# One flamingo block on one core: second scores half a slot behind the first, weights made ternary before they are transposed, steps of the engines in another order

### Which function is being tuned?

```python
# x: (8, 128, 256) f32, ctx: (8, 128, 64), weights 1024x256, 1024x256, 256x1024
def bit_linear(x, w, b):
    scale_x = 127.0 / clip(max(abs(x), axis=-1), 1e-5)
    x_dq = clip(round(x * scale_x), -128, 127) / scale_x
    gamma_w = clip(mean(abs(w)), 1e-5)
    w_dq = clip(round(w / gamma_w), -1, 1) * gamma_w      # ternary
    return einsum('bsd,hd->bsh', x_dq, w_dq) + b
# attention: 32 query heads, 8 kv heads of width 8; the context is both key and value
x = x + tanh(g_xattn) * softmax_attention(layernorm(x), ctx, ctx)
h = silu(bit_linear(layernorm(x), gate_w, gate_b)) * bit_linear(layernorm(x), val_w, val_b)
x = x + tanh(g_ffn) * bit_linear(h, out_w, out_b)
```

### What does the change do?

The second scores of a batch start half a slot earlier (place 4 of slot k+1), both halves of the values fall into one slot, and everything from the first feed-forward product on starts a slot earlier, so that there are 19 slots. The weights are rounded where they lie (the first two by VectorE, the third by GpSimd), ScalarE takes the sign of (rounded minus magic number) into bf16, TensorE transposes that in bf16 in six units, and VectorE copies each from PSUM. The split of the later keys moves on GpSimd behind the split of batch 2's queries, their transposes to slots 1 and 2. The norm behind the attention is done a slot earlier, except that of the last batch. ScalarE copies both banks of batch 1's transposed queries. The orders of steps on VectorE and GpSimd change accordingly.

```diff
-    UP, DOWN = B + 2, B + 4
+    UP, DOWN = B + 1, B + 3
+    OFF = KV // 2
...
-    WR = 2
+    WR = NB // 2
...
-    WC = 4
-    K_BANK = (4, 5, 6, 4)
-    SUM_AT = {(0, 3): 0, (1, 2): 1, (2, 1): 2}
+    RH = HID * E // P // 2
+    K_BANK = (4, 6, 6, 6)
+    KEYS_AT = {(1, 2): 1, (1, 3): 2, (2, 0): 3}
+    SUM_AT = {(0, 2): 0, (0, 3): 1, (1, 0): 2}
+    SIGN_AT = {(1, 3): 0, (2, 2): 1, (3, 1): 2}
...
+            return n if 0 <= n < B - 1 else B - 1 if n == B else None
...
-        w_at = {(1, 3): 0, (1, 5): 1, (1, 6): 2, (1, 7): 3, (2, 3): 4, (2, 4): 5, (2, 6): 6, (3, 0): 7, (3, 4): 8,
-                (3, 6): 9, (4, 4): 10, (4, 6): 11}
-        gamma_at = {(1, 0): 0, (2, 0): 1, (2, 7): 2}
+        w_at = {(2, 5): 0, (2, 7): 1, (3, 5): 2, (3, 7): 3, (4, 5): 4, (5, 5): 5}
+        gamma_at = {(0, 7): 0, (1, 2): 1, (1, 6): 2}
         for k in range(SLOTS):
             at = [None] * 8
             if k == 4:
-                at[1] = ("bias", 0)
+                at[2] = ("bias", 0)
             if 1 <= k <= B:
-                at[2] = ("max", k - 1)
-            if 6 <= k < B + 6:
-                at[4] = ("xq", k - 6)
+                at[1] = ("max", k - 1)
+            if x_batch(k - 5) is not None:
+                at[2] = ("xq", x_batch(k - 5))
...
+        def scores_at(k, u):
+
+            n = KV * (k - 1) + u - OFF
+            return (n // KV, n % KV) if 0 <= n < KV * B else None
...
+            def round_out(half):
+
+                cols = slice(half * RH, (half + 1) * RH)
+                pool.wait_ge(wgam_step, 6)
+                nc.gpsimd.tensor_scalar(w_sb[2][:, cols], w_sb[2][:, cols], w_gam[:, 2, 2:3], MAGIC,
+                                        ALU.mult, ALU.add).then_inc(o_rounded, 1)
+
+            norm1_scales(0, 0)
+            norm1_scales(0, 1)
             for i in range(5):
                 split_q(1, i)
-            for i in range(4):
-                split_k_rest(i)
-            norm1_scales(2, 0)
-            norm1_scales(2, 1)
+            norm1_scales(1, 0)
+            norm1_scales(1, 1)
...
+                x_b = x_batch(k - 4)
+                if 0 <= t < B - 1:
                     quantise_hidden(t, 0)
                     quantise_hidden(t, 1)
-                if 5 <= k < B + 5:
-                    quantise_x(k - 5, 0)
-                if 4 <= k <= UP:
-                    norm2(k - 4, 0)
-                if 5 <= k < B + 5:
-                    quantise_x(k - 5, 1)
-                if t == 0:
-                    quantise_hidden(0, 0)
-                    quantise_hidden(0, 1)
-                if UP < k < B + 4:
-                    norm2(k - 4, 0)
-                if 4 <= k < B + 4:
-                    norm2(k - 4, 1)
                 if k + 2 < B:
                     split_q(k + 2, 0)
                     split_q(k + 2, 1)
-                if 4 <= k < B + 4:
-                    norm2(k - 4, 2)
+                if x_b is not None:
+                    quantise_x(x_b, 0)
                 if k + 2 < B:
-                    for i in range(2, 5):
-                        split_q(k + 2, i)
-                        if i - 2 < len(units):
-                            ternary(units[i - 2])
-                if k == 1:
+                    split_q(k + 2, 2)
+                if x_b is not None:
+                    quantise_x(x_b, 1)
+                if k + 2 < B:
+                    split_q(k + 2, 3)
+                    split_q(k + 2, 4)
+                if k == 0:
+                    for i in range(4):
+                        split_k_rest(i)
                     value_tiles()
                 if group:
                     norm1_scales(group, 0)
                     norm1_scales(group, 1)
+                if k == 2:
+                    round_out(0)
+                    round_out(1)
                 if 3 <= k < B + 3:
                     attend(k - 3, 0)
                     attend(k - 3, 1)
-                for n in units[3:]:
-                    ternary(n)
+                if x_batch(k - 3) is not None:
+                    for i in range(3):
+                        norm2(x_batch(k - 3), i)
...
+            def sign_weights(i):
+
+                if i < 2:
+                    act.wait_ge(w_rounded, i + 1)
+                else:
+                    act.wait_ge(o_rounded, 2)
+                nc.scalar.activation(w_tern[i][:], w_sb[i][:], ACT.Sign, bias=neg_magic[:]).then_inc(w_signed, 1)
...
+                if b == 1:
+                    act.wait_ge(q_tr, 2 * b + 2)
+                    nc.scalar.activation(q_stack[:, b, QH:QCOLS], ps[:, 2 * (fill_no["q", b, 0] % 2) + 1, :].bitcast(BF16),
+                                         ACT.Copy).then_inc(q_late, 1)
...
-                    if k == 1 and p < 3:
-                        keys(p + 1)
+                    if (k, p) in KEYS_AT:
+                        keys(KEYS_AT[k, p])
                     if (k, p) in SUM_AT:
                         sum_weights(SUM_AT[k, p])
-                    if UP <= k < UP + B and p % 2 == 0:
+                    if (k, p) in SIGN_AT:
+                        sign_weights(SIGN_AT[k, p])
+                    if UP <= k < UP + B and p % 2 == 1:
                         silu(2 * (k - UP) + p // 2)
-                    b = k - 3
-                    if 0 <= b < B and p == 0:
+                    b = k - 2
+                    if 0 <= b < B and p == 3:
                         act.wait_ge(pv_full, 2 * b + 2)
                         if b == 0:
                             act.wait_ge(w_summed, 3)
                         nc.scalar.activation(oT[:, b % 2, :], ps[:, 6, :], ACT.Copy).then_inc(oT_done, 1)
-                    if 0 <= b < B and p == 1:
+                    b = k - 3
...
-            def clip_weights(n):
-
-                dve.wait_ge(misc_free, turn_no[("w", n)] + 1)
-                if n >= WC:
-                    dve.wait_ge(w_done, n - WC + 1)
-                nc.vector.tensor_scalar(w_clip[:, n % WC, :], w_round[:, n % 2, :], MAGIC - 1, MAGIC + 1,
-                                        ALU.max, ALU.min).then_inc(w_clipped, 1)
+            def move_weights(n):
+
+                which, r = n // WU, n % WU * WR
+                dve.wait_ge(misc_full, turn_no[("w", n)] + 1)
+                if which == 2:
+                    dst = outT[:, r:r + WR, :].rearrange("p r d -> p (r d)")
+                    src = misc_b
+                else:
+                    dst = gvT[:, which, :, r:r + WR, :].rearrange("p c r h -> p c (r h)")
+                    src = misc_b.rearrange("p (c n) -> p c n", c=KC)
+                nc.vector.tensor_copy(dst, src).then_inc(w_done, 1)
+
+            def round_weights(i):
+
+                dve.wait_ge(wgam_step, 2 * (i + 1))
+                nc.vector.tensor_scalar(w_sb[i][:], w_sb[i][:], w_gam[:, 2, i:i + 1], MAGIC, ALU.mult, ALU.add).then_inc(w_rounded, 1)
...
+                if 3 <= k < B + 3:
+                    denominators(k - 3)
+                if 1 <= k < B - 1:
                     queries(k + 1)
-                x_scales(k - 5, 7)
+                if k == 3:
+                    bias_parts(1)
+                x_scales(x_b, 4)
+                if pair:
+                    stats1_of(2 * pair, 0)
+                    stats1_of(2 * pair, 1)
+                x_scales(x_b, 5)
+                if k < B:
+                    row_max(k, 2)
+                weights_step(k, 2)
+                if k == 1:
+                    round_weights(1)
+                if k == 3:
+                    bias_parts(2)
+                x_scales(x_b, 6)
+                if x_batch(k - 3) is not None:
+                    stats2_of(x_batch(k - 3), 0)
                 if pair:
                     stats1_of(2 * pair + 1, 0)
                 if k == 3:
-                    bias_parts(2)
+                    bias_parts(3)
+                x_scales(x_b, 7)
+                if x_batch(k - 3) is not None:
+                    stats2_of(x_batch(k - 3), 1)
...
+                    pe.wait_ge(w_signed, which + 1)
                     for i in range(WR):
                         r = n % WU * WR + i
                         for c in range(KC):
                             if which == 2:
-                                src = w_sb[2][:].rearrange("p (c h r) -> p c r h", c=KC, r=NB)[:, c, r, :]
+                                src = w_tern[2][:].rearrange("p (c h r) -> p c r h", c=KC, r=NB)[:, c, r, :]
+                                at = i * KC + c
                             else:
-                                src = w_sb[which][:, r * E + c * P:r * E + (c + 1) * P]
-                            last = nc.tensor.transpose(misc[:, (i * KC + c) * P:(i * KC + c + 1) * P], src, ident[:])
+                                src = w_tern[which][:, r * E + c * P:r * E + (c + 1) * P]
+                                at = c * WR + i
+                            last = nc.tensor.transpose(misc_b[:, at * P:(at + 1) * P], src, ident_b[:])
...
-                        if 2 <= k < B + 2:
```

(109 more changed lines are left out.)

75 lines of the change are left out of this document (24 added, 51 removed).

### What does the profiler show before the change?

The page is one execution under the profiler, slowest core; times in us unless marked ns, Lnnn a source line. Parts: engine busy times, 40 slices in busy tenths (PEclk is TensorE's granted clock), DMA queues, the critical chain, the costliest instruction groups (busy, mean ns, idle before and its releaser), DMA issues.

```text
span 153.2 us, 3079 instructions
## 1 busy us (share of the span) xinstructions
PE 124.8 (81%) x995; PEld 65.7 (43%) x999; DVE 113.0 (74%) x282; ACT 92.3 (60%) x173; POOL 94.0 (61%) x168
## 2 busy tenths in 40 slices
PE   4985839659989974985997889888998899999552
PEld 4975628435645523434253333131323353443331
DVE  6977972755679875696798996623798978977881
ACT  3051645857979896487487888888543364335441
POOL 5359985389058377568955376856458775567610
PEclk9999985775599999789599999999999999999999
DMA  5599300000000000000000000000000011110112
GB/s 145 127 391 413 128 4 0 0 4 6 0 2 2 9 0 4 4 0 4 0 0 9 0 11 4 9 0 0 0 0 2 4 34 34 34 36 4 34 34 68
DMA packets 5236, 5.99 MB, mean 39 GB/s; under 512 B 2533, under 2 KB 4709, under 8 KB 4965
## 3 DMA queue, kind: packets, MB, share of 16 engines
q1 hardware_dynamic: 4181, 5.54, 10.4%
q10 hardware_dynamic: 1040, 0.26, 0.8%
HBM read 4.60 MB, written 1.05 MB: 37 GB/s over the span
## 4 chain that ended last, share of the span: by engine, by line
PE 43%; DVE 18%; POOL 17%; issue 11%; ACT 9%; POOLq 0%; ACTq 0%; DVEq 0%
PE ps L1038 8%; PE ps L1059 5%; PE ps L1025 5%; PE ps L1013 4%; PE ps L954 4%; DVE neg_max L674 4%; PE ps L1061 4%; PE ps L1086 3%; PE ps L1001 3%; ACT probs L523 3%; PE ps L1072 2%; POOL q_nat L318 2%; PE ps L1045 2%; POOL outT L415 2%; POOL x L355 1%
## 5 line engine op out<-in xcount | busy, mean ns | idle before, releaser
L674 DVE TENSOR_REDUCE neg_max<-ps 128x8 f32<-128x1024 f32 x32 | 38.6, 1213 | 6.0 <-PE ps L1013 6.0
L523 ACT ACTIVATE probs<-ps 128x512 f32<-128x512 f32 x64 | 34.8, 592 | 6.7 <-PE ps L1025 6.0
L1025 PE MATMUL ps<-q_stack,k_stack 50*128 50x512 bf16 x64 | 17.6, 419 | 3.7 <-ACT probs L523 3.2
L583 ACT ACTIVATE hqT<-ps 128x512 bf16<-128x512 bf16 x16 | 8.7, 594 | 19.2 <-PE ps L1072 19.2
L1013 PE MATMUL ps<-k_stack,q_stack 48*128 48x128 bf16 x256 | 15.0, 242 | 6.1 <-DVE neg_max L674 5.3
L1059 PE MATMUL ps<-gvT,xqT 128*128 128x512 bf16 x60 | 18.3, 382 | 1.7 <-DVE w_sb L783 1.2
L1038 PE MATMUL ps<-probs,v_tiles 128*32 128x512 f32 x128 | 18.5, 651 | 0.3 <-ACT probs L523 0.3
L1013 PEld LDWEIGHTS ps<-k_stack,q_stack 48*128 48x128 bf16 x256 | 9.4, 104 | 19.9 <-issue 19.4
L783 DVE TENSOR_TENSOR w_sb<-gate,ps 128x512 f32<-128x512 f32 x16 | 10.9, 681 | 5.2 <-ACT gate L530 5.2
L398 POOL TENSOR_SCALAR w_sb<-w_sb,hgam 128x1024 f32<-128x1024 f32 x7 | 7.9, 1126 | 10.0 <-DVE hgam L807 10.0
L504 ACT ACTIVATE w_round<-ps,w_gam 128x512 f32<-128x512 f32 x12 | 8.2, 686 | 9.2 <-PE ps L954 7.5
(11 more groups left out here) (117 smaller groups left out, 244.1 us busy)
## 6 DMA issues: line engine op xcount, KB each, us to landing
w_sb<-in_L_ffn_gate_w SPq DMA_DIRECT2D x1, 1024.0 KB, 9.5
w_sb<-in_L_ffn_val_w SPq DMA_DIRECT2D x1, 1024.0 KB, 12.5
w_sb<-in_L_ffn_out_w SPq DMA_DIRECT2D x1, 1024.0 KB, 14.4
out<-y SPq DMA_DIRECT2D x8, 128.0 KB, 1.7
x_sb<-in_x SPq DMA_DIRECT2D x1, 512.0 KB, 10.4
ctx_sb<-in_ctx ACTq DMA_DIRECT2D x1, 256.0 KB, 3.8
x_sb<-in_x SPq DMA_DIRECT2D x2, 128.0 KB, 3.2
x_sb<-in_x SPq DMA_DIRECT2D x1, 256.0 KB, 3.9
```

The source lines that it names most:

```text
L523: nc.scalar.activation(probs[:, n % PRING, :], ps[:, 4 + n % 2, :], ACT.Exp, scale=SCALE).then_inc(exp_done, 1)
L674: nc.vector.tensor_reduce(neg_max[:, b % 2, :].rearrange("s (e pg) -> s e pg", e=2)[:, :, p * G:(p + 1) * G], ps[:, at:at + 2, :].rearrang ...
L1025: nc.tensor.matmul(ps[:, 4 + n % 2, :], k_stack[row:row + ROWS, b, p, :], q_stack[row:row + ROWS, b, p * G * S:(p + 1) * G * S], start=Tru ...
```

### How fast was the old version?

| what | before |
|---|---|
| median of three runs | 152.97 us |
| the profiled execution: its time, its span | 154.99 us, 153.2 us |
| TensorE busy, share of the span | 124.8 us, 81% |
| VectorE busy | 113.0 us, 74% |
| ScalarE busy | 92.3 us, 60% |
| GpSimd busy | 94.0 us, 61% |
| mean granted clock of TensorE, share of full | 0.922 |
| first row maximum of slots 0 to 7 starts at | 12.00, 19.49, 33.66, 46.30, 55.34, 67.47, 78.29, 86.21 us |

### Did it help?

Slower: a run takes 2.8% more time than it did.

The changed kernel took 158.18 us, the median of four runs (157.27 to 159.02), against 153.72 for the kernel before in the runs beside it (152.85 to 155.04): ratio 1.0281, interval 1.0166 to 1.0396. So it is slower, by about 2.8%; the interval leaves open whether by more than 2%. Ratios and intervals here use only runs within about 1.5% of the fastest run of their kernel beside it ("fast" runs), while medians and ranges are of all runs. The kernel before does not have one time: over all its runs its span went from 148.5 us at a mean granted clock of 0.966 to 153.9 at 0.897, and the profile shown ahead (153.2 us, 0.922) lies in the upper half.

A forecast was written before the change was run, and what follows sets the result against it. The prediction took a ring of waits over four engines to bound the kernel where the change acts. From 152.97 us it subtracted 9 for slots 1 to 5 and 2 for the dropped slot: about 142 us, range 136 to 149.

The forecast's parts named there:

- a ring of waits over four engines: Where the change acts, waits over four engines, not one engine at its limit, were said to bound the kernel; ceiling 19 us.
- way to 156 us: Second scores half a slot earlier stretch slots 6 and 7 to 11.8 us, slots 1 to 5 stay; slower by over 2%: 0.04.
- Slots 1 to 5 would lose half of their excess over slot 6, 9 us: Slots 1 to 5, 11.8 us each against slot 6's 7.9, would save 9 us, half of the 19 us ceiling.
- One slot fewer at the end, 2 us: At the end, dropping one slot would save 2 us, at most 4.7, since its work is only moved.
- The later keys leave GpSimd's way to batch 2's queries, 3 to 4 us early on: Early on, moving the later keys' split out of GpSimd's way to batch 2's queries was estimated at 3 to 4 us.
- VectorE gains a microsecond or two: In the weight path, VectorE would take on about a microsecond or two more work.

### Why was the prediction wrong?

The measured outcome has one main cause: the new order of steps makes TensorE, which takes its program in order, stand at transposes whose bank or whose input another engine has not made ready, and whose results are not needed yet; behind the longest of these holes its clock then falls to half. In slots 2 and 3 the second weight unit waits 2.10 and 1.27 us for VectorE's copy of the first out of the shared PSUM bank, which lies behind a row maximum; in slot 11 batch 6's quantised input is waited for 2.46 us, three slots ahead of its use, and the clock is at half for the 10 us that follow. With these orders altered (weights spread over six slots, the quantised inputs of batches 6 and 7 turned late) and the rest of the change kept, the kernel took 151.38 us instead of 158.18, beside 153.57 for the kernel before.

The prediction said that a ring of waits over four engines bounds the kernel, but it summed its gains from busy times and slot lengths; waits made by the new order stood only in its way to 156 us, and not the ones that came, and the clock stood nowhere. Its steps, one by one:

- **Slots 1 to 5 would lose half of their excess over slot 6, 9 us: over-sized, and the sum left out what surrounds them.** They lost 6.0 us (58.8 to 52.8): slots 1, 4 and 5 gave 10.2, but slots 2 and 3, with two weight units each, took 25.9 us instead of 21.7. With one weight unit a slot these two took 22.0, and slots 1 to 5 together 50.4, which is 8.4 us below the kernel before and close to the 9, though two of the weight units then stood in slots 6 and 7. Around them slot 0 started 1.1 us later and took 1.3 us more, slots 6 and 7 took 1.3 us more, where more of VectorE's small steps now stand between slot 7's maxima: 2.3 us were left at the end of slot 7. I counted cheaper weight operations by busy time and did not look at where in VectorE's order the new copy stands.
- **One slot fewer at the end, 2 us: wrong in sign.** Behind slot 7 the kernel lost 4.8 us. Going back to 20 slots did not help (158.18 us again), so it is not the slot but what TensorE waits for and the clock behind it. From the end of slot 7's maxima to the end of the span the changed kernel took 66.1 us and the kernel before 61.3. With dummy products (whose results nothing reads) in TensorE's holes, which held the clock at full there, and every wait kept, it took 62.7: by this, half clock was 3.4 of the 4.8 us. With the two batches' inputs turned late and no dummies it took 63.6: the first product with the out weights came 5.5 us sooner behind slot 7 (25.6 us after 31.1), but 3.0 of these were given back after it, where a hole of 1.45 us and half clock stood again.
- **The later keys leave GpSimd's way to batch 2's queries, 3 to 4 us early on: no gain.** The transposes of these queries began at 23.29 us, before at 23.03. GpSimd had them ready at 16.7 us, 6.3 us earlier than before, but VectorE's first split took longer and the slots in front began later.
- **VectorE gains a microsecond or two: right for the weights, short for the whole.** Its work on the weights grew by 1.7 us, but it is busy 5.8 us more (118.8 after 113.0); much of the rest is small steps that took longer, such as a cast for the quantised input (0.46 us on the mean after 0.28). This did not set the time: at 118.7 us busy the reordered kernel was 6.8 us faster.
- **The way to 156 us that I named, slots 6 and 7 stretched to 11.8 us each by second scores that follow their maxima more closely, and no gain in slots 1 to 5: near the time, by luck.** Slots 6 and 7 took 14.9 us together and slots 1 to 5 did gain; the loss lay elsewhere.
- **The mechanism that I missed: the granted clock of TensorE.** I took durations from rows at whatever clock they had and let it be. The changed kernel's runs had mean clocks of 0.854 to 0.870, those of the kernel before 0.897 to 0.966. With dummies in the holes the clock rose to 0.932 to 0.977 and the time fell to 156.04 us (153.39 in the fastest run): part of the loss, and behind slot 7 most of it, but not all. At a clock of 0.932 that kernel took 156.18 us, the kernel before 152.73.

What stays open: the weight units and the late inputs were altered together in the fastest kernel, and its front ran at full clock until about 21 us where the profiled run of the change fell at 12. By the traces slots 2 and 3 gave 4.0 us, the stretch behind slot 7 gave 2.5, the slots ahead of slot 2 gave 1.4, and slots 4 to 7, which took up two weight units, cost 1.7: together 6.2, the difference of the two spans. In the 4.0 neither the late inputs nor the start have a part: a kernel with late inputs, late norm and two weight units a slot reached slot 2 at 29.66 us, the fastest kernel at 29.50, and still took 25.8 us for slots 2 and 3, the fastest 22.0. How much of the 4.0 is the holes and how much the half clock behind them is not settled: with the statistics and norm scales in the order of before, and two weight units a slot, these slots took 22.8, at full clock from 40 to 50 us where the changed kernel had 0.83. Which of the two alterations gave the 2.5 behind slot 7, and how much of that is the clock, is not shown.

### What carries over to other kernels?

On an engine that runs in order, ask of each moved step not only when its result is needed but when its input is ready, and what stands behind it in the queue: the transposition placed three slots early held up everything behind it for 2.46 us. A PSUM bank that is shared, and emptied by a loaded engine, is a queue too: with one weight unit a slot TensorE did not wait for it here, with two it waited 2.10 and 1.27 us. And when a change removes work from TensorE, look for the holes it leaves: those of 2.46 and 2.10 us were paid twice here, once as a wait and once at half clock (for about 10 and 3 us); the one of 1.27 us was not. Moving one hole only showed the next.

### What did the runs show of the hardware that was not expected?

The clock makes runs of the same program differ: the kernel before took spans of 148.5 us at 0.966 and 153.9 at 0.897. What half clock costs depends on the stage: about 1% for the kernel before when its clock fell at about 12 instead of 22 us (without its first dummy products), and 3.4 us behind slot 7 in the changed kernel (66.1 us, and 62.7 with the clock held at full by dummy products). The Trainium skill, "TensorE: Matmul & The Clock Gate", section "Part 1: The HAM clock gate (the "warmup" mystery)", says that the array's clock has two levels, 1.2 and 2.4 GHz, chosen by how busy TensorE has been. The trace agrees: windows away from a change show 0.50 or 1.00, and the fall at 114.6 us in the changed kernel comes after the emptiest window around it (TensorE busy for 0.20 of the 2 us from 112 to 114).

Starting GpSimd's query split earlier slowed VectorE's beside it. VectorE's timeline of the changed kernel, and then of the kernel whose statistics and norm scales stand in the order of before:

```profile
8.13 0.92 DVE L656 TENSOR_TENSOR q_res<-xn,q_nat 128x256 f32<-128x256 f32 x1
9.08 0.78 DVE L659 CAST q_nat<-q_res 128x512 bf16<-128x512 f32 x1
9.89 0.71 DVE L662 TENSOR_TENSOR q_nat<-q_res,q_nat 128x256 bf16<-128x256 f32 x1
```

```profile
7.14 0.42 DVE L657 TENSOR_TENSOR q_res<-xn,q_nat 128x256 f32<-128x256 f32 x1
7.60 0.43 DVE L660 CAST q_nat<-q_res 128x512 bf16<-128x512 f32 x1
8.06 0.42 DVE L663 TENSOR_TENSOR q_nat<-q_res,q_nat 128x256 bf16<-128x256 f32 x1
```

The first subtraction took 0.92 us against 0.42, the cast 0.78 against 0.43 and the last subtraction 0.71 against 0.42. GpSimd was at work on its split from 6.94 us in the changed kernel; with the old order it started only at 10.23, after these. The Trainium skill, "SBUF — State Buffer", section "SBUF: two separate sides", says that VectorE and GpSimd share a pair of ports that one operation holds for its whole length, VectorE's only where it has two SBUF inputs or runs in a mode that uses two ports. These rows agree in that VectorE's operations were slower beside GpSimd's; that the ports were the reason no run here shows.
